# Angle tables and weight quantising moved from the first stage into attention's first steps; x1 in v's banks

## The edit

The preparation keeps the row parts, the position parts (now VectorE and ScalarE, in two halves) and the first product of the angles. The rest of the angle tables, and the quantising, splitting, transposing and copying of the weights are called by `run_steps` between the first steps of attention (`aside`), with two buffers of halves for three, and `ps_out` as the PSUM for the transposes. The angles live in the buffer `memory` until the scans need it. x1 is transposed into `ps_v` and no longer into the single banks; on VectorE the scans of the imaginary part stand ahead of attention's reciprocal. At the end of `gate_up` TensorE makes the first chunk's gate products, which `hidden` made at its start; both share their PSUM banks.

```diff
-def run_steps(eng, step, offsets, unroll, first, last):
+def run_steps(eng, step, offsets, unroll, first, last, aside=None):
 
     total = NC + max(offsets)
     def go(j, k):
@@ -119,6 +119,8 @@
             step(*chunks)
     for s in range(first * unroll):
         go(s // unroll, s % unroll)
+        if aside:
+            aside(s)
...
+            def apart(half, j):
+
+                dve.wait_ge(cast_done, 2 * j + half + 1)
+                link(dve.tensor_tensor(place[:, half, :, :], place[:, half, :, :],
+                                       w.pos[:, j, half * TPC:(half + 1) * TPC, :], ALU.subtract), f"rest{half}{j}")
...
+            dve.wait_ge(place_in, 32)
+            for half in range(2):
+                link(dve.tensor_tensor(place[:, half, :, :], place[:, half, :, :],
+                                       b2[:, :].unsqueeze(1).to_broadcast([P, TPC, H]), ALU.add), f"place{half}")
             dve.wait_ge(spec_done, 2)
-            for h in range(KH):
-                link(dve.scalar_tensor_tensor(out=w.wv[:, h, :], in0=psG[:, H:2 * H], scalar=-1.0 / H,
-                                              in1=w.wv[:, h, :], op0=ALU.mult, op1=ALU.add))
             link(dve.tensor_copy(grow[:, :], psG[0:NCOL, 0:H]))
             for i in range(PARTS):
                 link(dve.tensor_copy(gpart[:, i, :], grow[:, :]))
                 if i < PARTS - 1:
                     link(dve.tensor_tensor(grow[:, :], grow[:, :], gpart[:, i, :], ALU.subtract))
             mark["parts"] = count[0]
...
+            for j in range(PARTS - 1):
+                for half in range(2):
+                    apart(half, j)
+            dve.wait_ge(iota_ready, 1)
+            link(dve.tensor_copy(time[:, :], pos_int[:, :]), "time")
+            for h in range(KH):
+                link(dve.scalar_tensor_tensor(out=w.wv[:, h, :], in0=psG[:, H:2 * H], scalar=-1.0 / H,
+                                              in1=w.wv[:, h, :], op0=ALU.mult, op1=ALU.add))
+            dve.wait_ge(norm_in, 16 * 3)
+            link(dve.tensor_reduce(w.mean_beta[:, :], w.beta[:, :], AX_X, ALU.add))
+            link(dve.tensor_scalar(w.mean_beta[:, :], w.mean_beta[:, :], 1.0 / H, None, ALU.mult))
...
+            sp.wait_ge(dve_step, mark["parts_of_x"])
+            for i in range(PARTS):
+                sp.dma_start(dram.rows[PARTS * i:PARTS * (i + 1)].rearrange("s (p f) -> p s f", p=P),
+                             xpart[:, i, :].unsqueeze(1).to_broadcast([P, PARTS, P])).then_inc(rows_out, 16)
+            sp.dma_start(dram.rows[PARTS * PARTS:VROWS].rearrange("s (p f) -> p s f", p=P),
+                         keep[:, :].unsqueeze(1).to_broadcast([P, PARTS, P])).then_inc(rows_out, 16)
             sp.wait_ge(dve_step, mark["rows"])
...
-            pool.wait_ge(table_in, 16)
-            pool.wait_ge(small_in, 16 * 9)
-            pool.tensor_tensor(place[:, :, :], place[:, :, :], b2[:, :].unsqueeze(1).to_broadcast([P, T // P, H]),
-                               ALU.add).then_inc(pos_done, 1)
...
+            act.dma_start(place[:, :, :, :].rearrange("p a i h -> p (a i) h"), io["pos"]).then_inc(place_in, 16)
+            act.dma_start(b2[:, :], io["b2"]).then_inc(place_in, 16)
+            act.dma_start(freq[:, :], io["freqs"]).then_inc(freq_in, 16)
+            for dst, src in ((w.gamma[:, :], io["gamma"]), (w.beta[:, :], io["beta"]), (w.wo[:, :, :], io["wo_t"])):
+                act.dma_start(dst, src).then_inc(norm_in, 16)
+            for m, name in enumerate(("w_gate", "w_up", "w_down")):
+                act.dma_start(w.wnat[m][:, :, :], io[name]).then_inc(w.wnat_in, 16)
+
+            for j in range(PARTS):
+                for half in range(2):
+                    act.wait_ge(dve_step, mark[f"place{half}" if j == 0 else f"rest{half}{j - 1}"])
+                    act.activation(w.pos[:, j, half * TPC:(half + 1) * TPC, :], place[:, half, :, :], ACT.Copy)\
+                       .then_inc(cast_done, 1)
+            act.wait_ge(dve_step, mark["parts"])
+            for j in range(PARTS):
+                last = VROWS - PARTS + j + 1
+                act.dma_start(w.erow[j:last:PARTS, :], gpart[NSPEC:NCOL, j, :]).then_inc(parts_out, 16)
+            act.wait_ge(freq_in, 16)
             act.wait_ge(dve_step, mark["time"])
             for h in range(KH):
+                act.activation(w.angle[:, h, :], time[:, :], ACT.Copy, scale=freq[:, h:h + 1]).then_inc(w.turns_ready, 1)
...
-        memory = sb("memory", [P, 2, 2, KH, CH])
+        memory = w.memory
...
+        whalf = [sb(f"whalf{i}", [P, 2, WW], F16) for i in range(2)]
         bank = [psum(f"bank{i}", CH) for i in range(2)]
         ps_emb, ps_out, ps_v = psum("ps_emb", TPC * H), psum("ps_out", TPC * H), psum("ps_v", KH * CH)
 
+        spare = ps_out[:, :].bitcast(F16)
+        angles_done, tables_done, wtop_done, wall_done = (
+            sem(x) for x in ("angles_done", "tables_done", "wtop_done", "wall_done"))
+        weight_step = sem("weight_step")
+        wq_done, half_done, low_done = sem("wq_done"), sem("half_done"), sem("low_done")
+        piece_turned, piece_out = sem("piece_turned"), sem("piece_out")
...
                     for h in range(KH):
-                        turned(d, h, x2t[:, d.s2, :, :], x2_turned, x2t_done)
+                        turned(d, h, x2t[:, d.s2, :, :], bank[h][:, :], x2_turned, x2t_done)
                 if b:
                     wait(act, v_done, b.c)
                     for h in range(KH):
-                        turned(b, h, x1t, x1_turned, x1t_done)
+                        turned(b, h, x1t, ps_v[:, h * CH:(h + 1) * CH], x1_turned, x1t_done)
...
+            def first_half(m):
+                act.wait_ge(wq_done, 4 * (m + 1))
+                wait(act, piece_turned, 4 * (m - 1))
+                act.activation(whalf[m % 2][:, 0, :], w.wnat[m][:, :, :].rearrange("p b i -> p (b i)"), ACT.Copy,
+                               scale=wfac[:, m:m + 1]).then_inc(half_done, 1)
+
+            def out_of_spare(m):
+                for part in range(2):
+                    for q in range(2):
+                        n = 4 * m + 2 * part + q
+                        act.wait_ge(piece_turned, n + 1)
+                        act.activation(w.ffn[m][:, part, q * (WW // 2):(q + 1) * (WW // 2)],
+                                       spare[:, q * 1024:q * 1024 + WW // 2], ACT.Copy).then_inc(piece_out, 1)
+
+            def aside(s):
+                if s == 1:
+                    act.wait_ge(angles_done, 5)
+                    act.activation(w.sin[:, :, :], w.angle[:, :, :], ACT.Sin).then_inc(tables_done, 1)
+                    act.activation(w.cos[:, :, :], w.turns[:, :, :], ACT.Sin, scale=-1.0,
+                                   bias=w.eps[:, 2:3]).then_inc(tables_done, 1)
+                if s == 2:
+                    first_half(0)
+                if s == 3:
+                    first_half(1)
+                    out_of_spare(0)
+                if s == 4:
+                    first_half(2)
+                    out_of_spare(1)
+                    out_of_spare(2)
+
+            act.wait_ge(w.turns_ready, KH)
+            act.activation(w.turns[:, :, :], w.angle[:, :, :], ACT.Copy, scale=float(1 / TWO_PI), bias=MAGIC)\
+               .then_inc(w.turns_ready, 1)
+            act.wait_ge(w.turns_ready, KH + 1)
+            act.activation(w.turns[:, :, :], w.turns[:, :, :], ACT.Copy, bias=-MAGIC).then_inc(w.turns_ready, 1)
+            run_steps(act, step, OFFSETS, UNROLL, FIRST, LAST, aside)
...
                     pe.wait_ge(ln_attn.out_done, TPC * (b.c + 1))
+                    wait(pe, spun_done, 2 * b.c)
                     for h in range(KH):
-                        if d:
-                            pe.wait_ge(x2t_done, KH * d.c + h + 1)
                         for i in range(TPC):
-                            mm = pe.matmul(bank[h][:, i * P:(i + 1) * P], h0[:, b.s4, i, h * P:(h + 1) * P],
+                            mm = pe.matmul(ps_v[:, h * CH + i * P:h * CH + (i + 1) * P], h0[:, b.s4, i, h * P:(h + 1) * P],
                                            diag[:, i, :], start=True, stop=True)
                         mm.then_inc(x1_turned, 1)
                 if g:
                     pe.wait_ge(rows_in[g.s2], 16 * 2 * (g.half + 1))
                     wait(pe, hid_done, g.c)
-                    if b:
-                        pe.wait_ge(x1t_done, KH * b.c + 1)
+                    if d:
+                        pe.wait_ge(x2t_done, KH * d.c + 1)
                     pe.matmul(bank[0][:, :], w.vrow[:, :], rows[:, g.s2, :], start=True, stop=True)\
                       .then_inc(pre_done, 1)
                 if b:
                     pe.wait_ge(x1t_done, KH * (b.c + 1))
-                    wait(pe, spun_done, 2 * b.c)
                     for o in range(KH):
...
+            def turn_weights(m):
+                outs, ins = (KI, KH) if m < 2 else (KH, KI)
+                for part in range(2):
```

(181 more changed lines are left out.)

70 lines of the change are left out of this document (16 added, 54 removed).

## The computation

```python
emb = gene_emb[ids] + leaky(h) @ W2 + b2 + pos_emb          # h: from the expression value, or a special row
h = layernorm(emb) * gamma + beta
v = layernorm(h) @ Wv.T
rotors = exp(1j * t[:, None] * freqs[None, :])              # the angle tables: cos and sin, 256 x 1024
memory = cumsum(v * rotors, axis=time)
h = h + real(memory * conj(rotors)) @ Wo.T
x = act_qdq(layernorm(h))                                   # 16 bits, one scale for the whole tensor
up, gate = act_qdq(x @ q4(w_up).T), act_qdq(x @ q4(w_gate).T)   # q4: blocks of 32, 4 bits, scale max|w|/7
gate = act_qdq(gate * sigmoid_u16(gate))
out = h + act_qdq(gate * up) @ q4(w_down).T
```

## Baseline

| | us |
|---|---|
| median of 3 runs | 1774.99 |
| time of the profiled execution | 1775.38 |
| its span | 1773.5 |
| VectorE busy, whole span | 1395.9 (79%) |
| TensorE / ScalarE / GpSimd busy | 1500.8 / 1028.4 / 532.4 |
| VectorE busy in 20 to 40, 40 to 60, 60 to 80 us | 19.76, 19.31, 13.30 |
| VectorE busy in 80 to 90, 90 to 100, 100 to 110 us | 1.43, 2.32, 3.86 |
| VectorE / ScalarE busy in 280 to 360 us (80 us of steady steps) | 75.68 / 72.65 |

### Its profile

One profiled execution on the slowest core, in us unless ns is written; L12 is line 12 of the kernel. 1 busy time (PEld: TensorE's weight loads), 2 busy tenths in 40 slices (PEclk: granted clock), 3 DMA queues, 4 the chain that ended last, 5 costly groups with the idle time before them and its releaser, 6 DMA issues. The chain is left out here.

```text
span 1773.5 us, 26457 instructions
## 1 busy us (share of the span) xinstructions
PE 1500.8 (85%) x8182; PEld 900.1 (51%) x8182; DVE 1395.9 (79%) x2115; ACT 1028.4 (58%) x1910; POOL 532.4 (30%) x338
## 2 busy tenths in 40 slices
PE   0368888888888669999999999898787783999998
PEld 0246666666666434444444444333333331888887
DVE  8658999999999847777777777689999999454454
ACT  2368998989999632222222222289999996333332
POOL 4157888878888400000000000023322321000000
PEclk9989999999999879999999999999999997999999
DMA  3012222322223223333333333368888843468986
GB/s 123 14 38 86 99 102 103 108 97 93 103 105 107 88 85 128 135 133 142 142 136 125 131 133 137 132 239 302 301 301 300 305 158 115 147 221 305 330 309 243
DMA packets 100569, 283.87 MB, mean 160 GB/s; under 512 B 18335, under 2 KB 36262, under 8 KB 100390
## 3 DMA queue, kind: packets, MB, share of 16 engines
q1 hardware_dynamic: 77478, 249.69, 38.9%
q0 software_dynamic: 6144, 16.79, 3.2%
q10 hardware_dynamic: 16896, 16.78, 2.7%
HBM read 143.90 MB, written 139.30 MB: 160 GB/s over the span
## 5 line engine op out<-in xcount | busy, mean ns | idle before, releaser
L1099 POOL TENSOR_SCALAR hd_sigq<-hd_sig 128x1024 uint16<-128x1024 f32 x96 | 100.5, 1047 | 768.1 <-ACT hd_sig L1072 547.9
L874 ACT ACTIVATE gu_up<-gu_ps 128x1024 f32<-128x1024 f32 x96 | 98.3, 1024 | 371.3 <-PE gu_ps L804 371.3
L802 PE MATMUL gu_ps<-x_parts,ffn 128*128 (+1 forms) x768 | 291.9, 380 | 4.4 <-DVE x_parts L923 4.4
L803 PE MATMUL gu_ps<-x_parts,ffn 128*128 (+1 forms) x768 | 291.8, 380 | 0.0
L804 PE MATMUL gu_ps<-x_parts,ffn 128*128 (+1 forms) x768 | 291.8, 380 | 0.0
L1238 PE MATMUL dn_ps<-ffn,dn_hi 128*128 128x256 f16 x768 | 210.4, 274 | 14.6 <-DVE dn_lo L1253 14.4
L1239 PE MATMUL dn_ps<-ffn,dn_hi 128*128 128x256 f16 x768 | 210.1, 274 | 0.0
L1240 PE MATMUL dn_ps<-ffn,dn_lo 128*128 128x256 f16 x768 | 210.1, 274 | 0.0
L802 PE MATMUL hd_ps<-x_parts,ffn 128*128 (+1 forms) x384 | 147.6, 384 | 62.3 <-ACT hd_gate L1068 58.6
L1216 ACT ACTIVATE dn_int<-x_parts,factor 128x3072 int16<-128x3072 f32 x32 | 91.3, 2855 | 179.6 <-DVE dn_res L1258 86.9
L507 POOL DMA_INDIRECT gene<-in_gene_emb,ids x128 | 151.6, 1185 | 37.0 <-issue 30.6
(11 more groups left out here) (181 smaller groups left out, 3302.0 us busy)
## 6 DMA issues: line engine op xcount, KB each, us to landing
up_scratch<-gu_up SPq DMA_DIRECT2D x96, 512.0 KB, 2.6
prod_scratch<-hd_prod SPq DMA_DIRECT2D x72, 512.0 KB, 2.9
x_parts<-prod_scratch SPq DMA_DIRECT2D x24, 1536.0 KB, 9.1
bridge<-up_scratch SPq DMA_DIRECT2D x64, 512.0 KB, 4.0
h_scratch<-h SPq DMA_DIRECT2D x32, 512.0 KB, 2.6
x2t_scratch<-x2t SPq DMA_DIRECT2D x32, 512.0 KB, 2.6
bridge<-x2t_scratch SPq DMA_DIRECT2D x32, 512.0 KB, 4.0
hd_up_last<-up_scratch SPq DMA_DIRECT2D x32, 512.0 KB, 4.1
```

The source lines that it names most:

```text
L802: pe.matmul(ps[:, i * CH:(i + 1) * CH], wa, hi, start=(h == 0), stop=False)
L803: pe.matmul(ps[:, i * CH:(i + 1) * CH], wa, lo, start=False, stop=False)
```

## Expected

The prediction took VectorE's serial preparation and, in the steady step, a loop through scans, GpSimd, ScalarE and the reciprocal as the bounds. Gains of 20 + 17.5 + 2 = 39.5 us gave 1735.5 us, predicted as 1735, range 1716 to 1753.

## On the chip

The edit saved 2.8% of the run time.

The kernel after takes 1725.77 us (median of 4 runs, 1724.38 to 1727.66) against 1775.81 us for the kernel before beside it: ratio 0.9721, 95% interval 0.9707 to 0.9734, so 50 us less. The profiled spans are 1722.6 and 1773.5 us.

| from, to | before | after | difference |
|---|---|---|---|
| start, attention's memset | 77.71 | 25.15 | -52.6 |
| memset, first `back_re` (end of step 4) | 47.86 | 63.32 | +15.5 |
| first, fourth `back_re` | 48.74 | 63.70 | +15.0 |
| fourth, 32nd `back_re` (28 steps) | 442.6 | 418.0 | -24.6 |
| 32nd `back_re`, first product of `gate_up` | 28.0 | 27.3 | -0.7 |

What follows compares the result with a forecast made beforehand.

Steps and rivals of the forecast that it cites:

- first stage: Preparation and first five attention steps: attention starts 50 us earlier, 30 us come back, net gain 20 us.
- program order: First five steps: moved VectorE work, about 42 us, stands in order, so only 15 to 20 us counted as hidden.
- unpriced waits of TensorE and ScalarE over the spare bank: First five steps: TensorE and ScalarE wait for each other over the one spare PSUM bank; no size of its own.
- steady step: Repeating attention step of 16.03 us: loop opens and x1 wait goes, 0.65 us per step over 27 steps, 17.5 us.
- Feed-forward: Gap of TensorE between last up product and first gate product, 1143.5 to 1151.5: filling it brings about 2 us.
- The slower outcome: Whole kernel: moved work hides nothing, steady step stays at 16 us, about 1781 us; chance of slower 0.03.

## Review

### Why the prediction was right, and where its steps missed

Forecast were 1735 us and 40 us of gain; it took 1725.8 us, 50 less. The main cause is two gains of nearly equal size. Some 22 us come from the first stage: attention started 52.6 us earlier, and 30.4 us of that came back. Some 25 us come from the repeating attention step, which fell from 15.81 to 14.93 us. With VectorE's old order and x1's old PSUM banks both put back in the step, the kernel took 1752.5 us, 22.6 us under the kernel before; that is what the first stage and the earlier gate products bring together.

- The first stage: the prediction had attention start near 28 us, 30 us of the moved work come back, and 20 us stay. Attention's first instruction went from 77.71 to 25.15 us (near 26.1 us in five other traces), 30.4 us came back up to the fourth chunk's `back_re` (the product that reads the running sum back), and 22.1 us stayed. The net was right.
- How the 30 us come back was put down to program order, which was to hide 15 to 20 of about 42 us anywhere in the five steps, plus unpriced waits of TensorE and ScalarE over the spare bank. The traces show 48 us of moved VectorE work, of which 18 are hidden, and three parts. In the first two steps 18.4 us (angles and block maxima) cost 11.5: chunk 0's first `emb` comes 22.3 us after attention's start, 10.9 before. In the next two, about 15 us cost 4.0. Leaving out the quantising of the first two weights (some 13 us) won 0.6 us there (1.5 against a second trace with the same attention); VectorE then waited 4.64 us for v's products, so in these steps the chains from engine to engine are longer than VectorE's work. Behind the first `back_re` next to nothing is hidden: 17 us (89.61 to 106.60, of them 1.7 a wait for ScalarE) cost 15.0, and leaving out the third weight's quantising (9.6 us) won 10.2 us. So order alone was not the measure; what matters is whether the step still has waits.
- A part of the earlier start isn't moved work. Before, nine-row casts and differences of `grow` ran beside GpSimd's work on the position table and took 2 to 4 us each; after, 0.28 and 0.41. With the position table back on GpSimd, a VectorE instruction over 4 columns took 3.91 us for 0.17, attention started at 35.4 us and the kernel took 1732.5 us: by the medians 6 to 7 us of the 50 hang on this, 1.3 us of the later start being a table load of ScalarE that this edit also put in the way. The prediction named it and gave it no size. The Trainium skill, page "SBUF — State Buffer", section "SBUF: two separate sides", calls what VectorE and GpSimd share an exclusive lock that the first one holds for its whole instruction; the 4-column instruction of 3.91 us that ended with GpSimd's agrees.
- The steady step: the prediction saw the loop scans, GpSimd, ScalarE's squares, reciprocal, scans, and said that the scans ahead of the reciprocal open it. That is shown: with the old order alone put back, the kernel took 1753.7 us and the step 15.79 us. The size was the term that missed, 0.65 us a step for 0.88 (15.81 to 14.93). It was taken from two waits, 0.91 us before the reciprocal and 0.31 us before x1, and how they share in it was not said. With x1 back in the single banks the traced run has a step of 15.44 us, so the order alone brings 0.37 and the banks 0.51. Two of that kernel's four runs were 7 us faster; by them the banks bring nearer 0.3 and the order 0.6 (an estimate), so the split stays open. Once the loop is open, v's products are what VectorE waits for, and x1 is on their path; v's wait rose from about 0.5 to about 1.0 us without it. While the loop is closed, the banks bring nothing (1753.7 us with them, 1752.5 us without).
- Feed-forward: 2 us were forecast, from a gap of TensorE between 1143.5 and 1151.5 us. The last up product starts at 1143.90 us, and the three small products of the factors lie in the gap, at 1147.10. The traces show 3.6 us less up to the first `hd_gate`; with the products moved back to the start of the next stage the kernel took 1725.65 us, no slower. Open.
- The slower outcome, in which nothing is hidden and the steady step stays at 16 us, failed on both conditions.

### What to carry to other kernels

In a pipeline of several engines look for the loop that returns to itself one step later, and take the instruction that closes it out of the way of those that don't need it. Two changes to such a step need not add up: here the new banks brought nothing until the loop was open, so test the second one with the first in place. Work taken out of a serial prologue was nearly free here only in steps whose engine still waited for others (0.6 of 13 us); where the step was already full it cost all of its time, and ahead of the first chunk 11.5 of 18.4 us.

### What the runs showed of the hardware

A small VectorE instruction beside a long GpSimd one can take that one's time. With the position table on GpSimd, one over 128x4 took 3.91 us and one over 12x128 took 4.17 us, against 0.17 and 0.28 us alone; the next one, over 128x5, started at 18.12 us beside a GpSimd cast and still took 0.17 us. The same is seen inside attention. In the kernel after, while GpSimd makes `back_im`, `read` and `h`, the moved work takes twice its time and more, and GpSimd's `read` and `h` take longer too (3.68 and 3.85 us; 2.36 and 2.54 in the kernel before):

```profile
88.52 3.39 POOL L415 TENSOR_TENSOR back_im<-memory,sin 128x1024 f32<-128x1024 f32 x1 [5.69 <-DVE memory L643]
...
89.61 3.91 DVE L777 SCALAR_TENSOR_TENSOR whalf<-wnat,wfac,whalf 128x1536 f16<-128x1536 f32 x1
...
92.06 3.68 POOL L420 TENSOR_TENSOR read<-back_re,back_im 128x1024 f32<-128x1024 f32 x1
...
93.45 3.90 DVE L764 TENSOR_TENSOR wnat<-wnat,winv 128x1536 f32<-128x1536 f32 x1
...
95.69 3.85 POOL L424 TENSOR_TENSOR h<-h,beta 128x1024 f32<-128x1024 f32 x1
...
97.39 2.98 DVE L767 TENSOR_SCALAR wnat<-wnat 128x1536 f32<-128x1536 f32 x1
```

In step 3, with GpSimd idle, the same three take 1.81, 1.75 and 0.96 us: 6.3 us less. No run took GpSimd's work away in step 4, so that this is its price is read from the trace, not tried. GpSimd's gathers are longer beside VectorE's work as well: the first four of attention took 3.21, 1.80, 2.58 and 2.72 us while VectorE made the angles, 1.17 and three times 0.95 us in the kernel before, where VectorE stood still; why was not tried.

TensorE's granted clock, as a share of 2.4 GHz, was lower in the stretches that hold the moved work: from the memset to the fourth `back_re` its mean was 0.74 and 0.86 in the kernel after, 0.82 and 0.96 in the kernel before. In the kernel after TensorE was busy 1.24 of the 10 us up to 45 us, and from 45 to 55 us the clock was 0.50, the level of 1.2 GHz. It was busy 2.04 us from 98 to 108 us, and from 108 to 118 us, busy 8.69 us, it had 0.55; from 118 us on it was 1.00, the level of 2.4 GHz. The stretches, after and then before:

```profile
25.15:88.47 63.32, 32.75 (x144) 21.41 (x145) 50.50 (x91) 36.90 (x82) 30.13 (x19) 0.74 0.13 36
88.47:152.17 63.70, 51.04 (x278) 37.41 (x277) 54.76 (x108) 45.17 (x129) 41.80 (x21) 0.86 0.16 52
```

```profile
77.71:125.57 47.86, 30.47 (x142) 20.23 (x143) 17.87 (x66) 23.85 (x75) 21.94 (x19) 0.82 0.17 48
125.57:174.31 48.74, 41.16 (x206) 29.69 (x205) 43.49 (x102) 36.62 (x118) 38.63 (x21) 0.96 0.21 69
```

What that lower clock costs in these steps was not tried; a part of the 15.0 us behind the first `back_re` may be its price.
